# Reciprocals of 128 x 64 value sums by Newton steps on GpSimd, and a row store issued one step later on SyncE

**Trace summary.** How to read it: one execution, slowest core, us unless ns; L and a number is a source line. 1 busy time by engine, 2 the same in 40 slices (tenths; PEclk the granted TensorE clock), 3 DMA queues, 4 the chain that set the end, 5 groups by cost and what they waited for, 6 DMA issues and landing times.

```text
span 3005.6 us, 98048 instructions
## 1 busy us (share of the span) xinstructions
PE 2857.8 (95%) x26610; PEld 1168.1 (39%) x26610; DVE 2531.9 (84%) x2663; ACT 2387.9 (79%) x4498; POOL 584.3 (19%) x1530
## 2 busy tenths in 40 slices
PE   6989999999999999999999999999999999889998
PEld 3423333333333333333333333333333333378887
DVE  5699999999999999999999999999999999221111
ACT  5269999999999999999899999999999999612221
POOL 0002222222222222222111111111111111112331
PEclk9889999999999999999999999999999999999999
DMA  6313333333333333333323333323333333355553
GB/s 196 82 38 62 63 63 63 63 63 63 61 60 63 63 60 61 63 63 63 64 62 62 63 63 62 63 63 63 63 63 59 61 63 63 83 213 197 206 218 119
DMA packets 310716, 246.63 MB, mean 82 GB/s; under 512 B 249105, under 2 KB 286231, under 8 KB 292503
## 3 DMA queue, kind: packets, MB, share of 16 engines
q1 hardware_dynamic: 303770, 229.91, 34.2%
q0 software_dynamic: 6912, 16.28, 1.5%
HBM read 186.77 MB, written 27.04 MB: 71 GB/s over the span
## 4 chain that ended last, share of the span: by engine, by line
PE 83%; issue 5%; DVE 4%; ACT 4%; POOL 1%; SPq 1%; DMA 1%; POOLq 0%; ACTq 0%; DVEq 0%
PE pv L528 35%; PE st L502 30%; PE ring L599 5%; PE st L610 5%; PE ring L511 4%; DVE chunk_max L798 3%; ACT big L677 2%; PE ring L472 2%; ACT pv_sb L670 1%; POOL v_unit L927 1%; PE st L445 1%; SPq L350 1%; PE st L588 0%; DVE stats L737 0%; DMA o_in<-pv_sb 0%
## 5 line engine op out<-in xcount | busy, mean ns | idle before, releaser
L677 ACT ACTIVATE big<-st 128x512 f32<-128x512 f32 x4096 | 2200.4, 595 | 261.2 <-PE st L502 171.0
L798 DVE TENSOR_REDUCE chunk_max<-ring 128x1 f32<-128x1024 f32 x2048 | 2342.3, 1209 | 39.7 <-PE ring L511 39.5
L528 PE MATMUL pv<-big,v_unit 128*32 128x256 f32 x16384 | 1310.3, 391 | 63.8 <-POOL v_unit L927 36.9
L511 PE MATMUL ring<-keys,queries 48*128 48x512 f16 x4096 | 1289.8, 394 | 17.4 <-DVE chunk_max L798 15.6
L502 PE MATMUL st<-queries,keys 51*128 51x512 f16 x4096 | 1263.1, 382 | 4.6
L502 PEld LDWEIGHTS st<-queries,keys 51*128 51x128 f16 x4096 | 332.7, 93 | 902.8 <-issue 830.7
L528 PEld LDWEIGHTS pv<-big,v_unit 128*32 128x32 f32 x16384 | 326.5, 108 | 719.8 <-issue 706.9
L511 PEld LDWEIGHTS ring<-keys,queries 48*128 48x128 f16 x4096 | 410.5, 110 | 70.9 <-DVE chunk_max L798 43.7
L954 POOL TENSOR_TENSOR o_pairs<-o_in 128x256 f32<-128x256 f32 x128 | 93.5, 731 | 1283.1 <-DMA o_in<-pv_sb 1283.1
L697 ACT ACTIVATE big<-ring,b_sb 128x256 f32<-128x256 f32 x184 | 77.2, 471 | 241.2 <-PE ring L599 241.2
L599 PE MATMUL ring<-big,v_all 128*128 128x256 f32 x736 | 164.3, 382 | 0.8 <-DVE big L887 0.8
(11 more groups left out here) (96 smaller groups left out, 744.6 us busy)
## 6 DMA issues: line engine op xcount, KB each, us to landing
keys<-k_parts SPq DMA_DIRECT2D x256, 256.0 KB
v_all<-w SPq DMA_DIRECT2D x46, 1024.0 KB, 6.8
keys<-k_parts SPq DMA_DIRECT2D x256, 128.0 KB
o_in<-pv_sb SPq DMA_DIRECT2D x1024, 32.0 KB, 2.2
queries<-q_parts SPq DMA_DIRECT2D x256, 32.0 KB
queries<-max_parts SPq DMA_DIRECT2D x384, 1.0 KB
x_sb<-x SPq DMA_DIRECT2D x4, 1024.0 KB, 9.5
token_rows<-wide SPq DMA_DIRECT2D x4, 1024.0 KB, 4.6
```

The lines of the kernel that those rows point to most:

```text
L511: ins = nc.tensor.matmul(ring[:, c % 2, half, :], queries[0:SPLIT_ROWS, t, qt:QB:QT], keys[0:SPLIT_ROWS, t, kc * KCHUNK + half * 512:kc * ...
L528: last = nc.tensor.matmul(pv[c:c + VCOL, lo:hi], v_unit[:, t, j, :], probs[:, j % PBUFS, lo:hi], start=(j < 4 and half == 0), stop=(j >= K ...
L677: nc.scalar.activation(probs[:, j % PBUFS, :], st[:, j % STBUFS, :], ACT.Exp, scale=0.25).then_inc(st_taken, 1)
L798: nc.vector.tensor_reduce(chunk_max[:, t, c // NKC, c % NKC:c % NKC + 1], ring[:, c % 2, :, :].rearrange("p a b -> p (a b)"), axis=X_AXIS, ...
```

**Starting point.**

| what | value |
|---|---|
| median of 3 runs | 3013.28 us (3006.17 to 3017.43) |
| profiled execution: its time, its span | 3007.37 us, 3005.6 us |
| busy share of the span: TensorE, VectorE, ScalarE, GpSimd | 95%, 84%, 79%, 19% |
| mean granted TensorE clock | 0.986 of full speed |
| `chunk_max` reduction on VectorE (L798) | 2048 of 1209 ns |
| reciprocal on VectorE (L805) | 128 of 545 ns |
| product `o_out` on GpSimd (L960) | 128 of 320 ns |

**Reference program.**

```python
xn = layernorm(x)                                     # x: 1 x 4096 x 256
qkv = (xn @ Wqkv + bqkv).reshape(b, s, 16, 48)        # 16 heads of depth 16
scores = einsum('bqhd,bkhd->bhqk', q, k) / sqrt(16)
attn = softmax(scores, axis=-1)
out = einsum('bhqk,bkhd->bqhd', attn, v) @ Wout + bout
# routed FFN: each token goes to the best of 8 experts (256 -> 1024 -> 256, gelu)
return x + out + ffn(xn)
```

**Patch.** VectorE no longer takes the reciprocal of the sums. GpSimd computes it from a first guess, made from the bits of the number, and three Newton steps: ten instructions on 128 x 64 values, each of which waits for the one before. On SyncE the store of a unit's rows is no longer issued behind that unit's eight loads but ahead of the next unit's.

```diff
--- before.py
+++ after.py
@@ -38,6 +38,8 @@
 PV_AT = 1
 LATE = 2
 PBUFS = 16
+INV_MAGIC = float(0x7ef31200)
+INV_STEPS = 3
 STBUFS = 3
 VCOL = 2 * D
 GROUPS = P // VCOL
@@ -152,6 +154,7 @@
         o_pairs = sb("o_pairs", [P, 2, 2, QW])
         o_sum = sb("o_sum", [P, 2, QW])
         inv_sum = sb("inv_sum", [P, QW])
+        inv_rest = sb("inv_rest", [P, QW])
         o_out = sb("o_out", [P, QW])
         wqk_sb = sb("wqk_sb", [P, KH, 2 * E])
         wvr_sb = sb("wvr_sb", [P, KH, E + N_EXPERTS])
@@ -374,8 +377,9 @@
                         sp.dma_start(queries[SHIFT_AT + n:SHIFT_AT + n + 1, 1 - t, :],
                                      max_parts[:, n * QT:(n + 1) * QT]).then_inc(b_loaded[1 - t], 16)
                     if sums:
+                        if not (isinstance(s, int) and s == 1):
+                            store_rows(s - 1)
                         load_sums(s)
-                        store_rows(s)
 
             step(-1, 1, first=True, sums=False)
             step(0, 0, first=True, sums=False)
@@ -392,6 +396,7 @@
             step(62, 0)
             step(62, 1, ahead=False)
             step(63, 0, ahead=False)
+            store_rows(UNITS - 2)
             load_sums(UNITS - 1)
             store_rows(UNITS - 1)
 
@@ -799,25 +804,18 @@
                                         ring[:, c % 2, :, :].rearrange("p a b -> p (a b)"),
                                         axis=X_AXIS, op=ALU.max).then_inc(ring_free, 1)
 
-            def invert(s):
-
-                wait(dve, o_summed, s)
-                nc.vector.reciprocal(inv_sum[:, :], o_sum[:, 1, :]).then_inc(inv_ready, 1)
-
             def negate(u, t):
 
                 wait(dve, ring_free, CHUNKS * (u + 1))
                 nc.vector.tensor_reduce(neg_max[:, t, :], chunk_max[:, t, :, :], axis=X_AXIS, op=ALU.max, negate=True).then_inc(neg_ready, 1)
 
-            def step(i, t, sums=True, between={}):
+            def step(i, t, between={}):
 
                 u = 2 * i + t + 2
                 wait(dve, neg_ready, u - 1)
                 for c in range(CHUNKS):
                     if c in between:
                         between[c]()
-                    if c == CHUNKS - 2 and sums:
-                        invert(u - 2)
                     max_chunk(u, t, c)
                     if c == 0 and not (isinstance(u, int) and u == 0):
                         negate(u - 1, 1 - t)
@@ -862,19 +860,17 @@
                 chained(nc.vector.tensor_reduce(top[:, :], other, axis=X_AXIS, op=ALU.add))
                 nc.vector.tensor_copy(slots[:, :], top[:, :]).then_inc(slots_ready, 1)
 
-            step(-1, 0, sums=False)
+            step(-1, 0)
             dve.wait_ge(ranks_ready, 1)
             nc.vector.tensor_copy(ranks[:, :, :, :].rearrange("p a t e -> p (a t e)"), pv[:, :]).then_inc(ranks_copied, 1)
-            step(-1, 1, sums=False)
+            step(-1, 1)
             dve.wait_ge(ranks_copied, 1)
-            step(0, 0, sums=False, between={6: sum_tiles})
+            step(0, 0, between={6: sum_tiles})
             step(0, 1, between={3: count_blocks, 10: place_tokens})
             with dve.Fori(1, 63) as i:
                 step(i, 0)
                 step(i, 1)
             negate(UNITS - 1, 1)
-            for s in range(UNITS - 2, UNITS + 1):
-                invert(s)
 
             dve.wait_ge(bias_added, TILES)
             for n in range(TILES):
@@ -948,6 +944,20 @@
                 if sums:
                     scale(u - 1)
 
+            def invert(s):
+
+                done = (1 + 3 * INV_STEPS) * (s - 1) + 1
+                total = o_sum[:, 1, :]
+                nc.gpsimd.tensor_scalar(inv_sum[:, :].bitcast(I32), total.bitcast(I32), -1.0, INV_MAGIC, ALU.mult, ALU.add).then_inc(inv_ready, 1)
+                for n in range(INV_STEPS):
+                    wait_alone(pool, inv_ready, done + 3 * n, pool_turns)
+                    nc.gpsimd.tensor_tensor(inv_rest[:, :], total, inv_sum[:, :], ALU.mult).then_inc(inv_ready, 1)
+                    wait_alone(pool, inv_ready, done + 3 * n + 1, pool_turns)
+                    nc.gpsimd.tensor_scalar(inv_rest[:, :], inv_rest[:, :], -1.0, 2.0, ALU.mult, ALU.add).then_inc(inv_ready, 1)
+                    wait_alone(pool, inv_ready, done + 3 * n + 2, pool_turns)
+                    nc.gpsimd.tensor_tensor(inv_sum[:, :], inv_rest[:, :], inv_sum[:, :], ALU.mult).then_inc(inv_ready, 1)
+                wait_alone(pool, inv_ready, done + 3 * INV_STEPS, pool_turns)
+
             def scale(s):
 
                 wait_alone(pool, sums_loaded, O_LOADS * s, pool_turns)
@@ -956,7 +966,7 @@
                 nc.gpsimd.tensor_tensor(o_sum[:, :, :], o_pairs[:, :, 0, :], o_pairs[:, :, 1, :], ALU.add).then_inc(o_summed, 1)
                 wait_alone(pool, o_summed, s, pool_turns)
                 wait_alone(pool, o_stored, DMA * (s - 1), pool_turns)
-                wait_alone(pool, inv_ready, s, pool_turns)
+                invert(s)
                 nc.gpsimd.tensor_tensor(o_out[:, :], o_sum[:, 0, :], inv_sum[:, :], ALU.mult).then_inc(o_scaled, 1)
 
             pool.wait_ge(v_copied, TILES)
```

**After the run.** Change in run time: +4.9%.

The changed kernel takes 3161.14 us (median of 4 runs, 3159.31 to 3165.18) against 3012.60 us before (median of 4 runs); the ratio is 1.0493, 95% interval 1.0477 to 1.0510. It is 4.9% slower, by 148.5 us. The profiled execution took 3161.05 us, its span is 3159.2 us.

What follows compares the result with a forecast made beforehand. The prediction took a GpSimd-SyncE ring, turning in 19.3 us after the change, to bound attention: 20 us in the second half, 100 in the first, less some 10 of lead, gave 3013 + 110 = 3123 us, range 3060 to 3175.

Steps and rivals of the forecast that it cites:

- The slack in the ring: GpSimd-SyncE ring before the change: about 1.9 us on SyncE before the copies, 3.2 us GpSimd idle before the next parts.
- The unhindered turn of 14.0 us: GpSimd-SyncE ring before the change: one turn without its slack, about 19.1 - 1.9 - 3.2 = 14.0 us.
- The two additions: Added to the ring: ten Newton instructions, 4.7 us less 0.6; store between copies and loads, 0.64 us plus about 0.5.
- the second half: Attention units without token scatter and bias in the ring: 0.35 us over today's unit, 20 us over some 60 units.
- The first half: Units with token scatter and bias in the ring: a pair gains about 2.3 + 0.9 us, 100 us over 63 units.
- The 10 us taken off: Attention: some 10 us of lead is used up first, subtracted from the forecast slowdown.
- TensorE's floor: Attention: TensorE's work plus its stop at the PSUM copy, some 18.6 us a unit; at most 44 us won.
- the rival that the ring stays hidden: Attention: instructions well under 4 us or store starts at once, TensorE's floor sets 2970 us; faster by over 0.5%: 0.11.

**Why the prediction was right in direction and short in size.**

**The main cause** is a ring between GpSimd and SyncE that turns once per attention unit: GpSimd makes the parts of the maxima, SyncE copies them, stores, and issues eight loads of the sums, GpSimd adds them up, inverts and scales, and then comes to the next parts. Before the change it had slack; after it the turn is longer (20.75 us in the 63 units with scatter and bias, 19.53 in the 61 behind them) than the 19.0 us that a unit took, and it sets the pace: from the first parts to the last, attention takes 148 us more. With the same ten Newton instructions and the same stores moved out of the ring the kernel took 3009.6 us, against 3161.1 with them inside and 3012.6 before. One more Newton step in the ring, 1.44 us long, gave 186 us more, and in the trace 1.44 us for each of 124 units.

**The slack in the ring** was put at 3.2 us of GpSimd's idle time before the parts, and about 1.9 us on SyncE between the last part and the copies. Right: both are gone afterwards. GpSimd waits for the maxima in only 4 of 128 units, and the copies start 0.09 us behind the last part, so that slack was 2.16 us (2.25 before, less 0.09). The unhindered turn of 14.0 us holds: 19.53 less the two additions measured below is 13.84 us.

**The two additions** were put at 4.1 us for the Newton steps (4.7 less 0.6) and 1.14 us for the store. Measured, from `o_sum` to `o_out` 5.09 us for 0.77, which is 4.32 us more, and from copies to loads 1.64 us for 0.27, 1.37 us more. Both were short by 0.2 us: the first of the ten instructions starts 0.36 us after the sum, where 0.18 us was taken for every hand-over, and the store starts 0.79 us after the copies, where 0.5 was taken. The turn was so forecast at 19.3 us (the terms make 19.24) and is 19.53. Because only what exceeds the old unit is paid, this small miss is a large one in the result: the 61 units of the second half pay 19.53 - 19.03 = 0.50 us each where 0.35 was forecast, 30 us for 20.

**The first half** was forecast as 100 us, from idle time of only 1.1 us in every second unit behind the token scatter. It paid 63 x (20.75 - 18.99) = 111 us.

**The 10 us taken off** for a lead that would be used up first had no row behind it, and nothing was gained by one: the first three units already take 7 us more than before. The three misses, 11, 10 and 17 us, are the 38 us by which 3123 us was too low. The time lay in the range.

**TensorE's floor** was the step that failed. It was put at 18.6 us a unit, so that 44 us could have been won, and the rival that the ring stays hidden at 2970 us. With the ring hidden and the reciprocal off VectorE, the kernel took 3009.6 us, ratio to before 0.999 (0.998 to 1.000). The floor left out the longer step where a unit begins, 0.32 us beside the 0.58 us at the copy of the sums, and is about 18.9 us. VectorE, 492 of 500 us busy before, was not the bound: freed of its reciprocal it was 484 us busy, and a unit took 18.93 us on average, for 19.01 before and 18.95 with the reciprocal on VectorE and only the store moved. So VectorE's freed time is worth about 0.02 us a unit. The 9 us by which the last copy of the sums came earlier than before were lost again at the end of attention, where the last rows were stored at the same time as before.

**The two parts share one reserve of slack**, which the prediction said only by its sum. The later store alone, with the reciprocal left on VectorE, took 3007.5 us, ratio 0.998 (0.997 to 0.9995). The Newton steps with that later store issued behind the next unit's loads and not ahead of them took 3030.5 us, 0.6% over before. Together, as changed, they cost 148.5 us.

**A second ring** the prediction did not name. With the Newton steps on GpSimd and the store left in its old place, behind its own unit's loads, the kernel took 3529.1 us (one run). SyncE then waits for the scaling before it issues the next loads of keys and queries, with the copies behind those, and a turn is 23.2 us. In the kernel before, this way had only some 0.2 us of slack a unit (4.32 us were added to it and 4.1 us paid); the 5 us of slack that the prediction counted belong to the other ring, and are of use only once the store is moved. So the move of the store is no mere addition to the cost: beside the Newton steps it saves some 370 us, and behind the loads it saves 499.

**Rivals.** A slowing of VectorE by GpSimd's work is not seen: a `chunk_max` reduction takes 1209 ns before, 1215 ns after, and 1217 ns in the kernel with the same work out of the ring, under 0.7% more, while GpSimd's busy time rose from 584 to 952 us. The Trainium skill, SBUF — State Buffer, section Who interferes with whom, says that `tensor_reduce` on this chip does not contend with GpSimd for their shared port; the trace agrees, by these numbers. A lower clock of TensorE is not the cause either. The granted clock fell from 0.986 to 0.965, to 0.932 with a fourth Newton step and to 0.908 with the old place of the store, and was 0.984 again with the same work out of the ring. But from 1600 to 2600 us of the changed kernel it was 1.00, and a unit still took 19.53 us. It was low where TensorE had stood: from 1501 to 1504.5 us, behind a stop of 2.03 us for the copy of the sums, it was 0.62 on average (its levels are 1.2 and 2.4 GHz), and eight products with the values took 1.08 us there for 0.64 elsewhere.

The Newton steps are priced above by their spacing, 1.44 us, not by the sum of their durations, 0.88 us. The Trainium skill, Perfetto Trace Analysis, section GPSIMD Engine Instruction, advises to time instructions of this engine by their start-to-start spacing or by wall-clock time; the run with a fourth step agrees, 1.44 us a unit from parts to parts, and 186 us by wall clock for 126 units.

**What to carry to other kernels.**

An engine that is 19% busy can still stand in a ring that sets the pace: before moving work to it, follow its chain through all engines and queues back to the same instruction, add up one turn without the waits, and compare that with the period. The slack in the ring is one budget for all that is put in, and the excess is paid every turn. An instruction that waits in an in-order queue, here the store, can close a ring of its own, so this is done for the new order as well as for the old. Where the chain must not grow, keep the work and change its place: what nobody waits for belongs behind what the next turn needs, here the scaling behind the next parts and the store behind the loads.

**What the runs showed of the hardware.**

A DMA issue of 0.65 us on SyncE lengthened the way through it by 1.37 us in the unit shown: 0.79 us pass from the end of the copies to its start and 0.20 us from its end to the first load, where loads straight behind the copies started after 0.27 us. Ten dependent GpSimd instructions on 128 x 64 values take 0.24 or 0.32 us each, with 0.18 to 0.20 us of hand-over between them and 0.36 us ahead of the first, so more than a third of the 5.09 us is waiting for the one before; VectorE did the same in one instruction of 0.55 us.
